# Two stacked group-convolution blocks: the stages of a step reordered, and the transposes of x split over two row tiles

### What does this kernel compute?

```python
h = group_conv1x1(x, w1, b1)            # 8 groups, 512 -> 128 channels
h = relu(bn(h, bn1...))
h = channel_shuffle(h, 8)
h = bn(depthwise3x3(h, dw_w, dw_b), bn2...)
h = bn(h, bn3...)
h = bn(group_conv1x1(h, w2, b2), bn4...)  # 8 groups, 128 -> 512 channels
x = relu(x + h)
```

### What was edited?

TensorE's order in a step goes from (middle 0, x 00, conv1 of layer 1, output 0, x 01, middle 1, x 10, output 1, x 11, conv1 of layer 0) to (middle 0, conv1 of layer 1, output 0, x 00, x 01, middle 1, x 10, x 11, output 1, conv1 of layer 0), where "x 01" is the transposes of part 0, channel pair 1. Conv1 of layer 0 now uses banks 4 and 5, conv1 of layer 1 banks 6 and 7.

x is loaded with even image rows on partitions 0 to 55 and odd rows on partitions 64 to 119, by two DMAs per part instead of one. Each transpose of x (112x128) becomes two (56x128), one per row half; for the first stage the two halves go to two different banks, and conv1 of layer 0 takes even rows as its part 0 and odd rows as part 1. In the middle, the two halves of a chunk go to the same bank, so they are done in four rounds in which the halves work on different chunks; the third and fourth round wait for the first and second to complete.

```diff
+CROSSED = ((0, 1), (2, 3), (1, 0), (3, 2))
+HALF = P // 2
...
-        x_sb = sb("x_sb", [TILE, UNITS, TILES, C])
-        xt_sb = sb("xt_sb", [P, CHUNKS, UPIX])
+        x_sb = sb("x_sb", [P, UNITS, TILES, C])
+        xt_sb = sb("xt_sb", [P, CHUNKS, 2, TILES * W])
...
-                sp.dma_start(x_sb[:, u, t:t + n, :], x_v[v][:, t:t + n, :]).then_inc(x_loaded[u][part], 16)
+                for r in range(2):
+                    sp.dma_start(x_sb[HALF * r:HALF * r + W, u, t:t + n, :], x_v[v][r][:, t:t + n, :])\
+                      .then_inc(x_loaded[u][part], 16)
...
+                pe.sem_inc(crossing, 1)
                 for k in range(2):
                     c = 2 * pair + k
                     for t in range(n):
-                        tr = pe.transpose(ps[:, bank + k, TILE * t:TILE * (t + 1)],
-                                          x_sb[:, uv, first + t, P * c:P * (c + 1)], ident_sb[0:TILE, 0:TILE])
+                        for r in range(2):
+                            rows = slice(HALF * r, HALF * r + W)
+                            tr = pe.transpose(ps[:, bank + r, W * (n * k + t):W * (n * k + t + 1)],
+                                              x_sb[rows, uv, first + t, P * c:P * (c + 1)], ident_sb[rows, rows])
...
-                for c in range(CHUNKS):
+                for k, cs in enumerate(CROSSED):
+                    if k >= 2:
+
+                        pe.wait_ge(mid_half, 4 * w + 2 * part + k - 1)
+                        pe.sem_inc(crossing, 1)
                     for t in range(n):
-                        tr = pe.matmul(ps[:, c, TILE * t:TILE * (t + 1)],
-                                       x_sb[:, uw, first + t, P * c:P * (c + 1)], ident_sb[0:TILE, 0:TILE],
-                                       start=False, stop=True, is_transpose=True, skip_group_check=True)
-                    if c % 2 == 1:
-                        tr.then_inc(mid_filled, 1)
+                        for r, c in enumerate(cs):
+                            rows = slice(HALF * r, HALF * r + W)
+                            tr = pe.matmul(ps[:, c, TILE * t + W * r:TILE * t + W * (r + 1)],
+                                           x_sb[rows, uw, first + t, P * c:P * (c + 1)], ident_sb[rows, rows],
+                                           start=False, stop=True, is_transpose=True, skip_group_check=True)
+                    tr.then_inc(mid_half if k < 2 else mid_filled, 1)
...
-                if here:
-                    transposes(s, u, i, 0, 0, 4, (xt_ready, 4 * s) if active(s, 1) else None)
...
-                    conv1(1, 0, src, (mid_ready, 4 * v + 2), free)
-                    conv1(1, 1, src, (mid_ready, 4 * v + 4), None)
+                    conv1(1, 0, src[:, :, 0:cut], (mid_ready, 4 * v + 2),
+                          (xt_ready, 4 * s) if active(s, 1) else (h_ready[1], 2 * v))
+                    conv1(1, 1, src[:, :, cut:], (mid_ready, 4 * v + 4), None)
                 if late:
                     out_part(s, u, i, 0, (mid_ready, 4 * w + 2) if mid else (o_ready, 4 * z))
                 if here:
-                    transposes(s, u, i, 0, 1, 4, (xt_ready, 4 * s + 1))
+                    transposes(s, u, i, 0, 0, 4, (h_ready[0], 2 * s) if active(s, 1) else None)
...
+                    transposes(s, u, i, 0, 1, 6, free)
                 if mid:
                     mid_part(s, u, i, 1, (o_ready, 4 * z + 2) if late else (mid_ready, 4 * w + 2))
                 if here:
...
-                    transposes(s, u, i, 1, 0, 6, free)
+                    transposes(s, u, i, 1, 0, 4, (xt_ready, 4 * s + 1))
+                    transposes(s, u, i, 1, 1, 6, (xt_ready, 4 * s + 2))
                 if late:
                     out_part(s, u, i, 1, (mid_ready, 4 * w + 4) if mid else (o_ready, 4 * z + 2))
                 if here:
-                    transposes(s, u, i, 1, 1, 4, (xt_ready, 4 * s + 2))
...
-                    conv1(0, 0, xt_sb, (xt_ready, 4 * s + 3), None)
-                    conv1(0, 1, xt_sb, (xt_ready, 4 * s + 4), None)
+                    for part in range(2):
+                        conv1(0, part, xt_sb[:, :, part, :], (xt_ready, 4 * s + 4), None)
```

More of the change, by code:

```diff
@@ L51 @@
 PER = C // GROUPS
+C1_BANK = (4, 6)
+CROSSED = ((0, 1), (2, 3), (1, 0), (3, 2))
+HALF = P // 2
 TAP_ORDER = ((0, 6, 0), (1, 4, 0), (0, 7, 0), (1, 5, 0), (0, 8, 0), (1, 6, 0), (0, 1, 1), (1, 7, 0),
@@ L59, in conv_stack_kernel @@
 def conv_stack_kernel(nc, x, cols, w1, w2, masks, ident, out):
-    x_v = x.rearrange("n (u t r) w c -> (n u) (r w) t c", u=UNITS, t=TILES)
+    x_v = x.rearrange("n (u t r) w c -> (n u) r w t c", u=UNITS, t=TILES)
     out_v = out.rearrange("n (u t r) w c -> (n u) (r w) t c", u=UNITS, t=TILES)
@@ L142, in conv_stack_kernel @@
         q_moved = [[sem(f"q{n}_moved_{slot}") for slot in range(2)] for n in range(LAYERS)]
+        crossing = sem("crossing")
+        mid_half = sem("mid_half")
         mid_filled = sem("mid_filled")
@@ L149, in conv_stack_kernel @@
         Q_DMAS = 16 * (P // QUAD)
+        X_DMAS = 16 * 2
         def halved(s, u, i, lag):
@@ L271, in transposes @@
                 if pair == 0:
-                    pe.wait_ge(x_loaded[uv][part], 16 * (img + 1))
+                    pe.wait_ge(x_loaded[uv][part], X_DMAS * (img + 1))
                 if free is not None:
@@ L286, in conv1 @@
                     pe.wait_ge(*free)
-                a, b = span(part)
                 for c in range(CHUNKS):
-                    mm = pe.matmul(ps[QUAD * c:QUAD * (c + 1), 6 + part, 0:b - a], w1_sb[:, n, c, :],
-                                   src[:, c, a:b], start=True, stop=True)
+                    mm = pe.matmul(ps[QUAD * c:QUAD * (c + 1), C1_BANK[n] + part, 0:src.shape[-1]], w1_sb[:, n, c, :],
+                                   src[:, c, :], start=True, stop=True)
                 mm.then_inc(c1_filled[n], 1)
@@ L354, in step @@
                     mid_part(s, u, i, 0, free)
-                if here:
-                    transposes(s, u, i, 0, 0, 4, (xt_ready, 4 * s) if active(s, 1) else None)
                 if back:
                     src = mid_sb[:, (u - LAG_C1) % UNITS, :, :]
-                    free = (h_ready[0], 2 * s) if active(s, 1) else (h_ready[1], 2 * v)
-                    conv1(1, 0, src, (mid_ready, 4 * v + 2), free)
-                    conv1(1, 1, src, (mid_ready, 4 * v + 4), None)
+                    cut = PARTS[1][0] * TILE
+                    conv1(1, 0, src[:, :, 0:cut], (mid_ready, 4 * v + 2),
+                          (xt_ready, 4 * s) if active(s, 1) else (h_ready[1], 2 * v))
+                    conv1(1, 1, src[:, :, cut:], (mid_ready, 4 * v + 4), None)
                 if late:
@@ L364, in step @@
                 if here:
-                    transposes(s, u, i, 0, 1, 4, (xt_ready, 4 * s + 1))
+                    transposes(s, u, i, 0, 0, 4, (h_ready[0], 2 * s) if active(s, 1) else None)
+                    if back:
+                        free = (h_ready[1], 2 * v + 2)
+                    else:
+                        free = (xt_ready, 4 * s) if active(s, 1) else None
+                    transposes(s, u, i, 0, 1, 6, free)
                 if mid:
@@ L391, in x_pair @@
                 if not isinstance(v, int) or v > 0:
-                    act.wait_ge(c1_filled[0], 2 * (v - 1) + part + 1)
-                a, b = span(part)
-                nc.scalar.copy(xt_sb[:, 2 * pair:2 * pair + 2, a:b], ps[:, bank:bank + 2, 0:b - a])\
+                    act.wait_ge(c1_filled[0], 2 * v)
+                first, n = PARTS[part]
+                dst = xt_sb[:, 2 * pair:2 * pair + 2, :, W * first:W * (first + n)]
+                nc.scalar.copy(dst.rearrange("p k r x -> p r k x"),
+                               ps[:, bank:bank + 2, 0:2 * n * W].rearrange("p r (k x) -> p r k x", k=2))\
                   .then_inc(xt_ready, 1)
@@ L402, in h_part @@
                     act.wait_ge(taps_done[n], LATER_TAPS * (v - 2))
[L403 to L408, removed]
+                if n == 0:
+                    rows, size = slice(1 + ROWS * uv + part, 1 + ROWS * (uv + 1), 2), TILES * W
+                else:
+                    a, b = span(part)
+                    rows, size = slice(1 + ROWS * uv + a // W, 1 + ROWS * uv + b // W), b - a
+                nc.scalar.activation(h_sb[n][:, rows, 1:1 + W],
+                                     ps[:, C1_BANK[n] + part, 0:size].rearrange("p (r w) -> p r w", w=W), ACT.Relu,
+                                     bias=shift_c[:, HIDDEN, BN * n:BN * n + 1]).then_inc(h_ready[n], 1)
             def tap0(n, y, uy, halves):
@@ L442, in step @@
                     mid_pair(s, u, 0, 1)
-                if here:
-                    x_pair(s, 0, 0, 4)
                 if back:
@@ L453, in step @@
                 if here:
-                    x_pair(s, 0, 1, 4)
+                    x_pair(s, 0, 0, 4)
+                    x_pair(s, 0, 1, 6)
                 if mid:
@@ L458, in step @@
                 if here:
```

(4 more changed lines are left out.)

### Where does the old version spend its time?

One profiled execution on the slowest core, in us unless ns is written; L12 is line 12 of the kernel. 1 busy time (PEld: TensorE's weight loads), 2 busy tenths in 40 slices (PEclk: granted clock), 3 DMA queues, 4 the chain that ended last, 5 costly groups with the idle time before them and its releaser, 6 DMA issues.

```text
span 2318.5 us, 67541 instructions
## 1 busy us (share of the span) xinstructions
PE 2157.5 (93%) x26146; PEld 1576.9 (68%) x26146; DVE 1983.0 (86%) x2135; ACT 1724.3 (74%) x2307; POOL 6.9 (0%) x9
## 2 busy tenths in 40 slices
PE   4899999999999999999999999999999999999986
PEld 2667767767667767766776776776776776676665
DVE  5998888888888888888888888888888888888893
ACT  2777777777777777777777777777777777777763
POOL 1000000000000000000000000000000000000000
PEclk7999999999999999999999999999999999999998
DMA  3688888888888887888888888888888888888854
GB/s 105 174 240 230 234 227 230 231 231 227 229 235 227 227 233 224 230 233 226 229 234 226 230 232 231 229 229 234 227 228 232 227 228 232 227 228 235 225 174 151
DMA packets 259739, 514.60 MB, mean 222 GB/s; under 512 B 25984, under 2 KB 26240, under 8 KB 259712
## 3 DMA queue, kind: packets, MB, share of 16 engines
q1 hardware_dynamic: 259712, 514.22, 80.0%
HBM read 205.84 MB, written 205.52 MB: 177 GB/s over the span
## 4 chain that ended last, share of the span: by engine, by line
PE 65%; ACT 17%; issue 13%; DVE 2%; DMA 1%; ACTq 1%; SPq 0%; DVEq 0%
PE ps L311 13%; PE ps L289 12%; PE ps L338 10%; PE ps L303 10%; ACT out_sb L436 9%; PE ps L333 8%; PE ps L326 5%; PE ps L279 4%; ACT mid_sb L425 4%; ACT xt_sb L395 4%; PE ps L307 2%; DVE acc_sb L599 1%; DMA q_sb<-acc_sb 1%; ACTq L390 0%; SPq L209 0%
## 5 line engine op out<-in xcount | busy, mean ns | idle before, releaser
L599 DVE SCALAR_TENSOR_TENSOR acc_sb<-h_sb,taps_sb,acc_sb 128x784 f32<-128x784 f32 x2048 | 1958.2, 1031 | 286.3 <-ACT h_sb L405 279.3
L436 ACT ACTIVATE out_sb<-ps 112x1024 f32<-112x1024 f32 (+1 forms) x512 | 441.5, 914 | 284.2 <-PE ps L338 284.2
L425 ACT ACTIVATE mid_sb<-ps 128x896 f32<-128x896 f32 (+1 forms) x512 | 393.9, 821 | 206.2 <-PE ps L311 206.2
L338 PE MATMUL ps<-ident_sb,mid_sb 128*112 128x128 f32 x3584 | 448.7, 277 | 0.0
L279 PE MATMUL ps<-ident_sb,x_sb 112*128 112x112 f32 x3584 | 429.9, 260 | 13.5 <-DMA x_sb<-x 7.6
L395 ACT COPY xt_sb<-ps 128x896 f32<-128x896 f32 (+1 forms) x512 | 418.3, 818 | 13.7 <-PE ps L279 13.7
L311 PEld LDWEIGHTS ps<-ident_sb,x_sb 112*128 112x128 f32 x3584 | 346.1, 141 | 104.4 <-issue 104.4
L338 PEld LDWEIGHTS ps<-ident_sb,mid_sb 128*112 128x112 f32 x3584 | 386.1, 134 | 33.9 <-issue 0.5
L311 PE MATMUL ps<-ident_sb,x_sb 112*128 112x112 f32 x3584 | 399.6, 263 | 0.0
L279 PEld LDWEIGHTS ps<-ident_sb,x_sb 112*128 112x128 f32 x3584 | 372.2, 142 | 17.8 <-issue 9.2
L405 ACT ACTIVATE h_sb<-ps,shift_c 128x448 f32<-128x448 f32 (+1 forms) x512 | 287.6, 588 | 66.0 <-PE ps L289 34.5
(11 more groups left out here) (61 smaller groups left out, 162.9 us busy)
## 6 DMA issues: line engine op xcount, KB each, us to landing
x_sb<-x SPq DMA_DIRECT2D x128, 896.0 KB, 6.0
out<-out_sb SPq DMA_DIRECT2D x128, 896.0 KB, 4.8
q_sb<-acc_sb SPq DMA_DIRECT2D x1024, 98.0 KB, 4.8
x_sb<-x SPq DMA_DIRECT2D x128, 672.0 KB, 6.8
out<-out_sb SPq DMA_DIRECT2D x128, 672.0 KB, 5.0
out_sb<-w SPq DMA_DIRECT2D x1, 128.0 KB, 5.7
ident_sb<-ident SPq DMA_DIRECT2D x1, 64.0 KB, 2.1
out_sb<-w SPq DMA_DIRECT2D x4, 16.0 KB, 4.3
```

Of the source, the lines that this page charges most:

```text
L338: tr = pe.matmul(ps[0:TILE, r, P * t:P * (t + 1)], mid_sb[:, uz, r, cut], ident_sb[:, :], start=False, stop=True, is_transpose=True, skip_ ...
L425: nc.scalar.activation(mid_sb[:, uw, 2 * pair:2 * pair + 2, a:b], ps[:, 2 * pair:2 * pair + 2, 0:b - a], ACT.Relu).then_inc(mid_ready, 1)
L436: nc.scalar.activation(dst.rearrange("p t (r c) -> p r t c", c=P), src, ACT.Relu).then_inc(o_ready, 1)
L599: nc.vector.scalar_tensor_tensor(out=total, in0=window, scalar=taps_sb[:, n, k:k + 1], in1=total, op0=ALU.mult, op1=ALU.add).then_inc(taps ...
```

### What were the times without the change?

| | before |
|---|---|
| median time | 2321.2 us |
| profiled execution's own time | 2320.25 us |
| its span | 2318.5 us |
| TensorE matmul busy | 2157.5 us (93%) |
| TensorE weight load busy | 1576.9 us (68%) |
| VectorE busy | 1983.0 us (86%) |
| ScalarE busy | 1724.3 us (74%) |
| share of the chain that ended last | PE 65%, ACT 17%, issue 13%, DVE 2% |
| DMA | 514.60 MB, queue 1 at 80.0% of 16 engines |

### What was expected?

TensorE with its waits for ScalarE's evictions bounds the 17.45 us step, VectorE being a 15.3 us floor. Savings of 2.3 us less new waits net 1.0 to 1.1 us, about 130 us in all: 2190 us, range 2110 to 2310 us.

### Did it help?

New time over old: 1.0164, so slower.

The changed kernel takes 2357.64 us (median of four runs, 2350.91 to 2365.35) against 2319.61 us before (four runs): a ratio of 1.0164, 95% interval 1.0130 to 1.0199. It is slower by 38 us, and the forecast was 130 us faster.

A forecast was written before the change was run, and what follows sets the result against it.

The forecast's parts named there:

- at some 33 to 60 ns per half, a pair fits: Gaps behind output and middle matmuls: split over two row tiles, two transposes need about half of 1.86 us.
- its rival for the slower side: Split transposes: halves don't overlap and crossings drain TensorE; 0.8 us per step added, near 2420 us; chance of slower 0.18.
- The forecast net gain: Whole TensorE step: 1.0 to 1.1 us less than 17.45 us, giving 16.4 us, about 130 us less over 128 steps.
- a gap of 1.1 us: After the output and middle matmuls: TensorE idles about 1.1 us for evictions, to be shared by two transposes.
- new waits for evictions: Output stages: the second waits about 0.7 us, the first about 0.2 us, for the middle's eviction a transpose used to cover.
- 2.3 us saved: TensorE's path: loses 0.8 us before conv1, 0.7 us of the last transpose, and conv1's 0.89 us wait for xt.

### Why was the prediction wrong?

**The main cause.** TensorE's loop of four steps grew from about 1680 to 2170 instructions, since each of 56 transposes a step became two, each with its weight load. The longer body is fetched again in every pass: 254 packets of 16 KB on the instruction queue from 400 to 2200 us, where the kernel before has none. TensorE stands still for 5.4 us a pass in gaps with no releaser (123 us in 23 passes); each of the 75 gaps of over 0.5 us from 200 to 2200 us ends 1.2 to 1.9 us after such a packet has landed, and behind 27 of the 29 at the jump back the granted clock falls to 0.50 for some us. Three runs show that the length of the code, and not the split, is the cause. With the order changed, nothing split and only the loop body doubled in length, the same matmuls took 2253.4 us instead of 2180.2 us, with 12 gaps of 3.8 us from 400 to 1900 us, one a pass. With the kernel before lengthened to about 1920 instructions by semaphore increments alone, TensorE stood still for 4.9 us at each jump back. With everything split but enough matmuls left out to bring the body to about 1660 instructions, the fetches and the gaps were gone.

**The failing step.** The prediction priced the doubled number of transposes by TensorE time alone ("at some 33 to 60 ns per half, a pair fits") and counted no cost of their instructions as code. Nothing in its sum, and nothing in its rival for the slower side, was about code: that rival named halves that don't overlap, at 100 ns each, and drains at the crossings, 0.8 us a step. Halves took 37.5 ns each (32 in 1.20 us), and the steps without a gap were shorter than before, not longer. The kernel before did show the instruction count (26146 matmuls and as many loads, 1634 per four steps) and the instruction queue (19 packets for the whole run, none in the steady part), from which it could have been seen that the code was not fetched again and was about to grow by a quarter.

**The order: right in size, in part by luck.** The forecast net gain was 1.0 to 1.1 us a step, for the order and the split together. The order alone gave it: the kernel took 2180.2 us, 141 us less than before, 1.1 us for each of 128 steps, and a step went from 17.5 to 16.33 us. But the forecast held the split to be needed, as two whole transposes (1.86 us) would not fit a gap of 1.1 us, and it took off 0.9 us for new waits for evictions. With whole transposes TensorE was busy for 97% of the span, and from 400 to 2000 us no matmul stood idle for an eviction. The forecast's own terms (2.3 us saved, 0.9 us lost) leave 1.4 us; from there to 1.0 or 1.1 us it names no term. And at 60 ns, the upper end of its price, the 32 halves of a part would take 1.92 us and not fit the gap either.

**The split: right in kind, small.** The first stage's transposes of the larger part took 1.20 us split and 1.70 us whole, the middle's 1.32 us split and 1.75 us whole, so halves overlap. An undisturbed step of the changed kernel is 15.9 to 16.0 us, 0.3 to 0.4 us below the order alone. Over 128 steps that would be 40 to 50 us more gain, an estimate from these steps. The fact that four whole pairs fit well enough (16.33 us) shows that the split had little left to win.

**The balance.** One pass after: three steps of 15.95, 15.88 and 16.02 us and one of 22.16 us, 70.0 us in all, as long as four steps before. Over 28 passes the mean is 70.9 us, and over the run it comes to 38 us more. By 2357.6 us against the 2130 to 2140 us estimated without gaps, the fetching costs some 220 us, over 30 passes 7 us each: 5.4 us of gaps, and some 1.5 us in the first step of a pass (17.4 us on average against 15.9 to 16.0 us), in most passes at the lower clock. With only the loop body doubled, the low clock cost as much: 17.95 us instead of 16.33 us for the step behind a jump.

The Trainium skill (page "Runtime: NRT & Kernel Launch", section "Instruction fetch mechanics") gives TensorE an instruction memory of 128 KiB, 2048 instructions, refilled in blocks of 16 KiB, and warns that a taken branch whose target lies outside the current window of two pages stalls until it is fetched. The runs agree on the blocks (5.16 MB in 315 packets) and on a stall at the jump back (3.36 us in the step shown). They differ on what a loop may use: bodies of about 1920 and 1930 instructions, below 2048, were fetched in every pass, and one of about 1680, more than six blocks, was not.

### What carries over to other kernels?

Count the instructions of a loop body as a resource of its own: a change that halves an instruction and doubles their number can cost more in code than it saves in time. Look at the instruction queue's packets within the steady part, not only in the whole run, and at idle time without a releaser at the first instruction of a pass. And measure an order and a split apart: here the order alone gained 141 us, and the split would have added 0.3 to 0.4 us a step, by its undisturbed steps, where the code fits.

### What did the runs show of the hardware that was not expected?

TensorE's loop stayed on the chip at about 1680 instructions and not at about 1920; where between them the limit lies, and whether it moves with the place of the body, was not tried. When a loop is fetched anew, the gap at the jump back is 3.6 to 4.9 us on average, and it ends 1.6 to 1.9 us after a packet of instructions has landed (29 gaps in the changed kernel, 14 with the loop body doubled). In the longest body, of about 3350 instructions, gaps stood at the jump alone, though its code came in at 166 packets in 1500 us. Gaps inside a pass, too, end 1.2 to 1.8 us after a packet has landed, so they are waits for code; they appeared only in the changed kernel (254 packets in 1800 us), and with only the middle split (214 packets in 1600 us) there were none; why packets come late there, the runs don't tell. A semaphore increment on TensorE's queue, thought to be nearly free, cost 135 ns of span each when 60 were added to a step, with the fetching and the lower clock that they brought included.
